# Transformer block with routed experts: stacks filled from SBUF instead of by way of DRAM, and the head's set-up rearranged

## The edit

Each part of q and k is copied from SBUF to its place in the stack, without the store in DRAM, and the three parts of the row maxima likewise. So that the rows of a part are in the stack's order, the columns of Wq and Wk are turned from (head, width) to (width, head) by two ScalarE copies at the start. ScalarE's next write to a buffer of parts now awaits the copies to the stack, where it awaited the store. q's copies are issued when q is split, without waiting for k. The modulation's columns are computed by matmuls with the weights as the stationary side, where rows were computed and then transposed. The constants that fill the k stacks move from VectorE to GpSimd, other constants change places, the load of the first expert's weights and the store of the null rows move behind unit 3, and the statistics of layer norm are taken in two passes.

```diff
-    "constants": (None, None, None, (-0.539, 0.064)),
-    "ones": (None, None, None, (0.164, 1.16)),
+    "constants": (None, None, None, (-0.5, -0.5)),
...
+        wqk_rows = z_all[0][:, 0:2 * DK * D].rearrange("p (w j n) -> p w j n", w=2, j=DK)
...
-                sp.dma_start(wqk_sb[:, n], w.rearrange("(j p) n -> p j n", p=P)).then_inc(attn_w_loaded, 16)
+                sp.dma_start(wqk_rows[:, n], w.rearrange("(j p) n -> p j n", p=P)).then_inc(qk_loaded, 16)
...
-                if key == ("constants", 1):
-                    sp.wait_ge(pool_const, NULL_MADE)
-                    sp.dma_start(routed_dram[NULL_ROW:NULL_ROW + P, :], null_rows[:, :]).then_inc(null_stored, 16)
-                    sp.dma_start(sum_dram[N:N + P, :], null_rows[:, 0:D]).then_inc(x1_stored, 16)
...
-                    sp.dma_start(mod_dram[:, :], mod_rows[:, 0:5 * D]).then_inc(mod_stored, 16)
+                    sp.dma_start(mod_dram[:, :], mod_rows[:, 2 * D:5 * D]).then_inc(mod_stored, 16)
...
                     sp.wait_ge(low_ready, 2 * u + w + 1)
-                    sp.dma_start(split_dram[u, w], parts[w]).then_inc(parts_stored[w], 16)
-                    if w == 1:
-
-                        for v in range(2):
-                            sp.wait_ge(parts_stored[v], 16 * (u + 1))
-                            if u >= STACKS:
-
-                                sp.wait_ge(st_filled, 2 * SLOTS * (u - STACKS + 1))
-                            stack = (q_stack, k_stack)[v][u % STACKS]
-                            for g in range(NTERMS):
-                                part = (Q_PART, K_PART)[v][g]
-                                src = split_dram[u, v, :, part, :].rearrange("(h d) t -> d h t", d=HD)
-                                sp.dma_start(stack[g * HD:(g + 1) * HD, :, :], src).then_inc(stack_loaded[u % STACKS], 16)
-                    if early < EARLY and u == 1 and w == 1:
+                    if u >= STACKS:
+
+                        sp.wait_ge(st_filled, 2 * SLOTS * (u - STACKS + 1))
+                    stack = (q_stack, k_stack)[w][u % STACKS]
+                    for g in range(NTERMS):
+                        part = (Q_PART, K_PART)[w][g]
+                        sp.dma_start(stack[g * HD:(g + 1) * HD, :, :], parts[w][:, part, :]).then_inc(stack_loaded[w][u % STACKS], 16)
+                    if early < EARLY and u == 3 and w == 1:
                         load_weights(early, first_w_loaded)
                         early += 1
+                        sp.wait_ge(pool_const, NULL_MADE)
+                        sp.dma_start(routed_dram[NULL_ROW:NULL_ROW + P, :], null_rows[:, :]).then_inc(null_stored, 16)
+                        sp.dma_start(sum_dram[N:N + P, :], null_rows[:, 0:D]).then_inc(x1_stored, 16)
...
-                    sp.dma_start(max_dram[u], max_parts[:, :, :]).then_inc(max_stored, 16)
-                    sp.wait_ge(max_stored, 16 * (u + 1))
-                    sp.dma_start(q_stack[u % STACKS][KS:KB, :, :],
-                                 max_dram[u].rearrange("h a t -> a h t")).then_inc(max_loaded[u % STACKS], 16)
+                    for a in range(3):
+                        sp.dma_start(q_stack[u % STACKS][KS + a:KS + a + 1, :, :],
+                                     max_parts[:, a, :]).then_inc(max_loaded[u % STACKS], 16)
...
+            act.wait_ge(qk_loaded, 32)
+            for n in range(2):
+                act.activation(wqk_sb[:, n].rearrange("p j (a d h) -> p (j a) d h", a=2, d=HD),
+                               wqk_rows[:, n].rearrange("p j (a h d) -> p (j a) d h", a=2, d=HD),
+                               ACT.Copy).then_inc(qk_turned, 1)
...
                     if u >= 1:
-                        act.wait_ge(parts_stored[w], 16 * u)
+                        act.wait_ge(stack_loaded[w][(u - 1) % STACKS], 16 * NTERMS * stack_turn(u - 1))
                     act.activation(parts[w][:, 0, :], misc[:, :], ACT.Copy,
...
                     if u >= 1:
-                        act.wait_ge(max_stored, 16 * u)
+                        act.wait_ge(max_loaded[(u - 1) % STACKS], 16 * 3 * stack_turn(u - 1))
                     act.activation(max_parts[:, 0, :], misc[0:HU, :], ACT.Copy, scale=-1.0).then_inc(mhigh_ready, 1)
...
-            modulation(0)
-
-            pe.wait_ge(setup_dve, 3)
+            pe.wait_ge(wmod_loaded[0], 16)
             for m in range(4):
-                ins = pe.transpose(misc2[0][:, m * B:(m + 1) * B], mod_rows[:, m * P:(m + 1) * P], ident[0:B, 0:B])
+                for j in range(DK):
+                    ins = pe.matmul(mx[0][:, m * B:(m + 1) * B], wmod_sb[:, j, m * P:(m + 1) * P], c_silu[:, j, :],
+                                    start=(m == 0 and j == 0), stop=(m == 3 and j == DK - 1), skip_group_check=True)
             ins.then_inc(setup_mm, 1)
...
                     for i in range(TT):
-                        own(dve.bn_stats(stats[:, i, :], xs[:, b * TT + i, :]))
-                        ins = dve.bn_aggr(moments[:, i, :], stats[:, i, :])
-                        if i < TT - 1:
-                            own(ins)
-                    ins.then_inc(stats_ready, 1)
+                        dve.bn_stats(stats[:, i, :], xs[:, b * TT + i, :]).then_inc(stats_ready, 1)
+                    for i in range(TT):
+                        dve.wait_ge(stats_ready, 2 * TT * b + TT + i)
+                        dve.bn_aggr(moments[:, i, :], stats[:, i, :]).then_inc(stats_ready, 1)
```

More of the change, by code:

```diff
@@ L161, in attention_steps @@
             spread(s, "constants", [("constants", 1)])
-            spread(s, "ones", [("ones", n) for n in range(STACKS)])
         if s == -2:
@@ L217, in sem @@
             return ctx.enter_context(nc.semaphore(name))
-        split_dram = nc.dram_tensor("split_dram", [UNITS, 2, P, 3, T], BF16)
-        max_dram = nc.dram_tensor("max_dram", [UNITS, HU, 3, T], BF16)
-        mod_dram = nc.dram_tensor("mod_dram", [B, 5 * D], F32)
+        mod_dram = nc.dram_tensor("mod_dram", [B, 3 * D], F32)
         gb_dram = nc.dram_tensor("gb_dram", [B, D], F32)
@@ L347, in build @@
         attn_w_loaded = sem("attn_w_loaded")
+        qk_loaded = sem("qk_loaded")
+        qk_turned = sem("qk_turned")
         first_w_loaded = sem("first_w_loaded")
@@ L368, in build @@
         low_ready = sem("low_ready")
-        parts_stored = [sem(f"parts_stored{w}") for w in range(2)]
-        stack_loaded = [sem(f"stack_loaded{i}") for i in range(STACKS)]
+        stack_loaded = [[sem(f"stack_loaded{w}_{i}") for i in range(STACKS)] for w in range(2)]
         mx_filled = sem("mx_filled")
@@ L375, in build @@
         mlow_ready = sem("mlow_ready")
-        max_stored = sem("max_stored")
         max_loaded = [sem(f"max_loaded{i}") for i in range(STACKS)]
@@ L415, in build @@
         STEPS = attention_steps()
-        IDENT_MADE, CAUSAL_MADE, V0_MADE, NULL_MADE, V1_MADE, CONSTS = 2, 4, 5, 6, 7, 15
+        IDENT_MADE, CAUSAL_MADE, V0_MADE, NULL_MADE, CONSTS = 2, 4, 5, 6, 15
         ON_ACT = ("h_cols", "values", "z_cols", "h2_cols", "router")
@@ L513, in _ @@
                     sp.dma_start(mods[:, :, :, :].rearrange("p b m d -> p b (m d)"),
-                                 mod_dram[:, 2 * D:5 * D].partition_broadcast(P)).then_inc(mods_loaded, 16)
+                                 mod_dram[:, :].partition_broadcast(P)).then_inc(mods_loaded, 16)
                 if key[0] == "split":
@@ L601, in _ @@
             made(CAUSAL_MADE)
+            own(pool.memset(v_rows[0], 0.0))
+            const(pool.memset(v_rows[0][:, :, :, HD:HD + 1], 1.0))
+            made(V0_MADE)
+            pool.memset(k_stack[0][96:128, :, :].bitcast(F32), TWO_ONES).then_inc(ones_made, 1)
+            pool.wait_ge(ones_made, 1)
             def early_constants():
-                own(pool.memset(v_rows[0], 0.0))
-                const(pool.memset(v_rows[0][:, :, :, HD:HD + 1], 1.0))
-                made(V0_MADE)
+                pool.wait_ge(xn_ready, TT)
                 own(pool.memset(null_rows[:, :], 0.0))
@@ L610, in early_constants @@
                 made(NULL_MADE)
[L612 to L615, removed]
                 own(pool.memset(earlier[:, :], 1.0))
@@ L629, in late_constants @@
                 const(pool.memset(before[:, 0, :], 0.0))
+            def late_constants():
+                pool.wait_ge(low_ready, 2)
+                for i in range(1, STACKS):
+                    pool.memset(k_stack[i][96:128, :, :].bitcast(F32), TWO_ONES).then_inc(ones_made, 1)
+                    pool.wait_ge(ones_made, i + 1)
+                own(pool.memset(v_rows[1], 0.0))
+                const(pool.memset(v_rows[1][:, :, :, HD:HD + 1], 1.0))
                 made(CONSTS)
@@ L658, in _ @@
                     b = key[1]
-                    pool.wait_ge(stats_ready, b + 1)
+                    pool.wait_ge(stats_ready, 2 * TT * (b + 1))
                     own(pool.tensor_scalar(rstd[:, :], moments[:, :, 1], EPS, None, ALU.add))
@@ L678, in _ @@
```

(32 more changed lines are left out.)

## The program it belongs to

```python
x = L0_attn_x                                   # 4 x 512 x 256
mod = (_silu(L0_c) @ L0_wmod).reshape(4, 6, 1, -1)
sa, ca, ga, sb, cb, gb = (mod[:, i] for i in range(6))
ga = (2 * (ga >= 0) - 1) * jnp.maximum(jnp.abs(ga), 0.25)      # gb alike
h = _layernorm(x) * (1 + ca) + sa
q, k, v = h @ Wq.T, h @ Wk.T, h @ Wv.T          # 16 heads of 16
w = softmax(q @ k.T / 4 + causal mask)
x = x + ga * ((w @ v) @ Wo.T)
h = _layernorm(x) * (1 + cb) + sb
probs = softmax(h @ gate_w); top 2 of 8 experts
x = x + gb * sum over the two: prob * ((silu(h @ w1) * (h @ w3)) @ w2)
```

## The kernel as it stood

| | |
|---|---|
| median of 3 runs | 569.39 us (566.31 to 570.6) |
| the profiled execution | 568.03 us, span 566.3 us |
| granted TensorE clock, mean | 0.923 |
| TensorE matmuls busy | 497.4 us (88%) |
| VectorE / ScalarE / GpSimd busy | 327.7 / 179.4 / 220.5 us |
| chain that ended last | TensorE 48%, DMA 21%, issue 10%, VectorE 10% |
| DMA | 64.00 MB, mean 113 GB/s |

### Profiler output for the unedited kernel

The page is one execution under the profiler, slowest core; times in us unless marked ns, Lnnn a source line. Parts: engine busy times, 40 slices in busy tenths (PEclk is TensorE's granted clock), DMA queues, the critical chain, the costliest instruction groups (busy, mean ns, idle before and its releaser), DMA issues.

```text
span 566.3 us, 10081 instructions
## 1 busy us (share of the span) xinstructions
PE 497.4 (88%) x3514; PEld 359.1 (63%) x3514; DVE 327.7 (58%) x738; ACT 179.4 (32%) x374; POOL 220.5 (39%) x235
## 2 busy tenths in 40 slices
PE   3959697999998989989986599799999999999990
PEld 1432353456554655546534488799999999999980
DVE  4358664875889776788256356855444453544420
ACT  1330153765566645755751311010110101011100
POOL 3320010221342265145418604764544445156542
PEclk9985597999999998999996689899999999999995
DMA  8299644724556091929267403754444344635321
GB/s 290 100 160 213 153 109 60 143 34 100 70 116 96 32 188 59 140 75 363 97 230 248 130 21 60 174 93 78 69 74 72 70 75 69 198 62 85 55 39 19
DMA packets 48177, 64.00 MB, mean 113 GB/s; under 512 B 5364, under 2 KB 38332, under 8 KB 48096
## 3 DMA queue, kind: packets, MB, share of 16 engines
q1 hardware_dynamic: 39104, 48.88, 36.4%
q0 software_dynamic: 9024, 14.47, 15.1%
HBM read 44.05 MB, written 21.39 MB: 116 GB/s over the span
## 4 chain that ended last, share of the span: by engine, by line
PE 48%; DMA 21%; issue 10%; DVE 10%; POOL 4%; SPq 3%; ACT 2%; DVEq 0%; POOLq 0%; ACTq 0%
PE mx L854 17%; DMA out<-xs,arena 9%; PE st L864 6%; DMA arena<-split_dram 6%; PE pv L975 5%; PE mx L931 4%; PE st L958 3%; SPq L531 3%; PE misc L910 3%; DMA split_dram<-arena 3%; PE mx L935 2%; PE misc L997 2%; DMA out<-sum_dram 2%; DVE row_max L1254 1%; PE st L962 1%
## 5 line engine op out<-in xcount | busy, mean ns | idle before, releaser
L854 PE MATMUL mx<-arena 128*128 128x128 f32 x1248 | 157.0, 281 | 8.8 <-DVE arena L1158 8.8
L854 PEld LDWEIGHTS mx<-arena 128*128 128x128 f32 x1248 | 152.6, 197 | 12.1 <-DVE arena L1158 10.4
L1254 DVE TENSOR_REDUCE row_max<-mx 128x1 f32<-128x512 f32 (+3 forms) x176 | 108.3, 637 | 42.4 <-PE mx L935 40.6
L776 ACT ACTIVATE arena<-st 128x512 f32<-128x512 f32 (+1 forms) x176 | 92.7, 555 | 55.6 <-PE st L962 53.2
L1164 DVE TENSOR_TENSOR arena<-arena,mx 128x512 f32<-128x512 f32 x39 | 26.8, 687 | 106.9 <-PE mx L854 106.9
L931 PE MATMUL mx<-arena 96*128 96x128 bf16 (+3 forms) x256 | 70.1, 332 | 21.1 <-DMA arena<-split_dram 15.9
L725 ACT ACTIVATE arena<-mx 128x512 f32<-128x512 f32 x39 | 23.3, 597 | 200.7 <-PE mx L854 200.7
L864 PE MATMUL st<-arena 128*128 x312 | 73.9, 380 | 0.9 <-DVE xs L1180 0.9
L650 POOL DMA_INDIRECT sum_dram<-xs,arena x26 | 41.4, 1593 | 75.4 <-DVE xs L1180 74.8
L958 PE MATMUL st<-arena 99*128 99x512 bf16 (+3 forms) x256 | 63.0, 307 | 0.0
L931 PEld LDWEIGHTS mx<-arena 96*128 96x128 bf16 x256 | 22.6, 104 | 63.7 <-DVE row_max L1254 27.5
(11 more groups left out here) (178 smaller groups left out, 537.1 us busy)
## 6 DMA issues: line engine op xcount, KB each, us to landing
arena<-split_dram SPq DMA_DIRECT2D x96, 128.0 KB, 6.0
arena<-w SPq DMA_DIRECT2D x24, 512.0 KB, 8.7
split_dram<-arena SPq DMA_DIRECT2D x16, 384.0 KB, 2.3
arena<-routed_dram SPq DMA_DIRECT2D x39, 129.5 KB, 2.1
xs<-x SPq DMA_DIRECT2D x4, 512.0 KB, 8.8
sum_dram<-xs SPq DMA_DIRECT2D x4, 512.0 KB, 10.1
arena<-wmod SPq DMA_DIRECT2D x3, 512.0 KB, 6.4
mods<-mod_dram SPq DMA_DIRECT2D x1, 1536.0 KB, 8.6
```

The costliest lines, as they stand in the source:

```text
L776: act.activation(probs[k][:, h0:h0 + nh, :], src, ACT.Exp).then_inc(exp_done, 1)
L854: ins = pe.matmul(bank[:, i * P:(i + 1) * P], up_w[k % 2][:, which, j, i * P:(i + 1) * P], xg_cols[:, j, :], start=(i == 0 and j == 0), st ...
L1254: dve.tensor_reduce(row_max[:, u % 2, i, h0:h0 + nh], mx[f % 2][:, 0:nh * w].rearrange("p (h s) -> p h s", h=nh), AX_X, ALU.max).then_inc( ...
```

## Timing with the edit

Slower: a run takes 7.7% more time than it did.

The changed kernel took 610.57 us (median of 4 runs, 608.7 to 617.1) against 568.12 us before: a ratio of 1.0765, 95% interval 1.0671 to 1.0858. It is slower by 7 to 9%.

A forecast was written before the change was run, and what follows sets the result against it. It took TensorE, busy 88% of the span, as the bound, except in the head. Head gain of 9 to 12 us, with shorter stalls (5 us) about offsetting ScalarE's waits: 10 us off, 559.5 us, 8 in 10 between 548 and 573.

The forecast's parts named there:

- As all that follows is TensorE's in order, this reaches the end: After the head: the first score's earlier start, 9 to 12 us, carries through to the kernel's end.
- the head's gain: Head, up to the first score matmul: without store and DRAM trips, it starts 9 to 12 us sooner, about 61.
- I count 3 to 4 us lost at each of units 3, 5 and 7: Units 3, 5, 7: ScalarE may write the next part only once copies land; 3 to 4 us lost at each.
- about what the shorter stalls return: Units 2, 4 and 6: stalls lose perhaps 5 us more, about offsetting the losses at units 3, 5 and 7.
- The first score should start 9 to 12 us sooner: Head: first score matmul, at 71.89 before, starts 9 to 12 us sooner, about 61.
- not 7: Head: unit 0's stacks should land about 7 us sooner; its maxima still take some 16 us.
- The strongest way to the other side: copies from SBUF to SBUF run slower than the loads did: Odd units: copies 4 us slower per six, engines stand 8 us each, 577 us; slower by over 1% given 0.13.
- The rival of the forecast: Slower SBUF copies at odd units: 24 us lost against 16 gained, 577 us; slower by over 1% given 0.13.

## Afterwards

### Why the prediction was wrong

**The main cause: one wait moved ahead in SyncE's queue.** The change issues q's copies as soon as q is split, and so the wait for a free stack, which stood behind the row maxima of another unit, now stands ahead of them. SyncE issues in order. For units 3, 5 and 7 the maxima of units 1, 3 and 5 stood behind a wait for the scores of units 0, 2 and 4, and behind six copies: complete at 100.2 us, issued from 107.8 us, while TensorE, out of work at 105.2, stood until 114.1. Three such waits make 27.1 us. With q's copies and their wait put back behind the maxima, at these three units alone, the changed kernel took 575.6 us instead of 610.6; with the wait alone added to the kernel before, 566.3 us became 589.4. So the wait does harm without any other part of the change. The second effect is smaller, 23 against 35 us: there only the wait stood ahead of the maxima, and the three waits came to 10.8 us.

**The clock made the cost larger than the waits.** In the changed kernel the first matmuls behind each wait ran slower: the score matmul of 512 columns took 0.59 us at 114.13 against 0.38 us in the ordinary run of the stage. Over the scored stretch TensorE was idle 33.2 us longer than before and busy 12.0 us longer with the same 1625 matmuls. With the wait alone added to the kernel before it was idle 11.4 us and busy 11.8 us longer, and the mean granted clock of the stretch fell from 0.97 to 0.92. The granted clock of the stretches that begin at the ends of the three waits, against its neighbours (us, TensorE busy first, clock behind the engines' columns):

```profile
114.20:125.00 10.80, 10.57 (x75) 4.40 (x75) 7.27 (x17) 6.41 (x13) 0.23 (x1) 0.84 0.90 206
125.00:150.00 25.00, 25.00 (x185) 14.48 (x184) 15.39 (x26) 15.95 (x33) 5.88 (x5) 1.00 0.17 29
...
189.10:200.00 10.90, 10.88 (x54) 5.83 (x55) 4.71 (x9) 5.13 (x12) 0.00 (x0) 0.50 0.52 84
...
269.00:282.00 13.00, 12.81 (x79) 6.76 (x80) 6.19 (x13) 6.79 (x16) 0.00 (x0) 0.65 0.45 72
```

From 189.1 to 200.0 the clock stood at 0.50, the lower of its two levels, 1.2 GHz: TensorE had stood still for 9.1 us just before, and was busy throughout after. The Trainium skill, "TensorE: Matmul & The Clock Gate", Part 1, says that the trace events of this clock gate hold half and full rate only, and nothing between. The 0.50 here and the 1.00 of 125 to 150 us agree; 0.84 and 0.65 are means over both levels.

**"As all that follows is TensorE's in order, this reaches the end."** The prediction let the head's gain pass to the end by TensorE's order alone. This step failed first: TensorE came to wait 27.1 us for SyncE's queue. The maxima pass through the same queue as q and k, and nothing in the prediction asks what stands behind the moved wait; its cost was put at nothing.

**"I count 3 to 4 us lost at each of units 3, 5 and 7."** The mechanism, ScalarE waiting for the copies to empty its buffer, was right and the term was too small. The prediction counted q's six copies alone. ScalarE stood again for k's: at unit 5, 4.61 us and then 5.37 us, 10 us in one unit. It also stood at unit 1, which was not counted, 3.74 and 5.76 us; in all it stood 38.4 us. A second pair of buffers gave 15.2 us back, and 17.2 us where q's copies stood behind the maxima again, against 9 to 12 us forecast. The forecast also set this loss against "about what the shorter stalls return", which it had put at 5 us: by its own terms the sum is some 5 us off the time before, not 10.

**"The first score should start 9 to 12 us sooner."** It started 2.0 us sooner (69.9 against 71.9). That is about what two executions of the same head differ by: the kernel before with the wait added, whose head is unchanged, had its first score at 70.0. The copies were no faster as a set than the route through DRAM: at unit 4 the time from the first issue until k had landed was 15.1 us (144.1 to 159.2, just before ScalarE resumed), against 15.2 us from the first store to the first matmul that awaited the loads before (134.3 to 149.5). Unit 0's k had landed by 37.5 us, when ScalarE resumed, 3.6 us sooner than before and not 7. Its maxima began only 1.3 us sooner, since a transpose ahead of them on TensorE waited 5.1 us for the evictions that ScalarE held up. The changed kernel, ScalarE and then TensorE:

```profile
31.10 0.60 ACT L748 ACTIVATE arena<-misc 128x512 bf16<-128x512 f32 x1 [3.74 <-DMA arena<-arena]
37.46 0.60 ACT L748 ACTIVATE arena<-misc 128x512 bf16<-128x512 f32 x1 [5.76 <-DMA arena<-arena]
...
38.83 1.12 PE L898 MATMUL misc<-ident,arena 128*128 128x128 f32 x4 [5.14 <-DVE arena L1242]
```

Unit 1's k, too, was still held behind the modulation store, and TensorE waited 4.6 us for it where it had waited 3.7. With a second pair of buffers the first score started at 64.3, and with q's copies behind the maxima as well at 66.4: 5.5 to 7.6 us sooner than before, so most of the head's gain had gone to ScalarE's waits.

**"The strongest way to the other side: copies from SBUF to SBUF run slower than the loads did."** The rival of the forecast made the copies 4 us slower per six, with ScalarE standing 8 us at each odd unit and a time of 577 us. The copies were slower, but by less: unit 4's twelve took 2.8 us more than its twelve loads. ScalarE did stand some 9.6 us at each odd unit, because it waited for q's and for k's. But this is not what made the loss: with q's copies back behind the maxima and a second pair of buffers the kernel keeps every copy and takes 558.4 us, 1.3% under the kernel before. That this lies close to the 559.5 us forecast is partly chance: the forecast already charged ScalarE's waits, which that kernel does not have.

### What to carry to other kernels

When a transfer is issued earlier in a queue that issues in order, move its wait with care: list what else passes through that queue between the old place and the new, and ask when each of those is needed. A direct copy also holds its source buffer until it has landed: here q's six copies took 8.9 us (144.1 to 153.0), where the store to DRAM took 2.3 us in the median. Count every buffer held, or add one. A stall of the bounding engine can cost more than its length, as the 10.8 us of waits here that cost 23: compare the busy time for the same instructions, not only the waits.

### What the runs showed of the hardware

A copy from SBUF to SBUF was dearer for the queue to issue than the load from DRAM of the same 128 KB: twelve took 7.76 us (0.65 us each; unit 3, with the wait put back) against 5.53 us (0.46 us each) for unit 4's loads in the kernel before. After its issue a single copy landed a little sooner, a median of 5.0 against 6.0 us, but a set of twelve did not: at unit 4 it took 15.1 us from the first issue to the last landing, where the loads took 12.3 us (137.2 to 149.5). These 2.8 us use up the 2.9 us that the store ahead of the loads had taken (134.3 to 137.2). Twelve copies are 1.57 MB in 15.1 us, 104 GB/s. The Trainium skill, "DMA: Bandwidth & Descriptors", section Bandwidth (where its 436 GB/s comes from), names 435 GB/s as the limit for transfers between SBUF and SBUF; this burst is at a quarter of it, so that limit is not what sets its time. What sets it, and what makes an issue dearer, was not separated.
